# Grouped attention with a score distance of 15 and ScalarE square sums; scan constants made in the stage of the scan's inputs

## The chip, the cores and the metric

The kernel runs on one core of a Trainium2 chip. The metric is the device time of one execution in microseconds (us). Inside the core five engines run their own instruction streams and meet at semaphores: PE (TensorE, matrix products), DVE (VectorE), ACT (ScalarE), POOL (GpSimd) and SP (which starts transfers). Between two stages all engines meet at a barrier, so a stage costs what its longest chain costs.

## The reference, cut to what matters

The model is a decoder of twelve sublayers on 4 batches of 256 tokens, width 256, each followed by a layer norm. Two sublayers are touched. The second one (`_L0_xattn_ref`) is grouped-query attention over 512 keys, with 16 query heads and 4 key heads of 128 elements:

```python
q = _rope(_rms_norm(q, q_norm_w), draft_pos)     # 16 heads x 128
k = _rope(_rms_norm(k, k_norm_w), all_pos)       #  4 heads x 128
# _rms_norm: w * x * rsqrt(mean(x * x over the 128 elements of a head) + 1e-6)
attn = softmax(q @ k^T / sqrt(128));  out = (attn @ v) @ Wo
```

The fourth one (`_L1_attn_ref`) is a selective scan over 512 channels and 16 states:

```python
A = -exp(A_log)                                  # decay rates
h = exp(delta * A) * h + delta * B * x_conv      # for each of 16 states, along time
y = sum over states (h * C) + x_conv * D         # D: the direct term
```

## The kernel before, in words

**Grouped attention** (`gqa`, line 555) is one stage, written as a loop over steps `s` that every engine walks through in the same order. In each step of the first 64 a projection "item" is made: per batch 4 key items, 4 value items and 8 query items, each 128 tokens by 4 heads of 128. PE projects it (L633), ACT copies it out of PSUM (L746). For the 12 items of a batch that are roped, POOL multiplies with the norm weight (L719) and then with the sine (L725), DVE multiplies with the cosine (L817) and forms the two halves of the rotation (L831, L832); ACT squares the item (L753) and DVE sums the squares of each head (L825). PE turns the rotated item (L645) and ACT stores it (L767). DVE takes the mean (L836), ACT the root (L775 for keys, L779 for queries), DVE the reciprocal (L847, L848).

A second chain follows in the same loop at a distance of `LAG` = 19 steps. Its unit is a head `c = s - LAG` of a batch, 64 in all: PE makes the scores (L654), DVE the row maxima (L853) and the bias (L856), ACT the exponentials with their sums (L786), DVE the normalised weights (L863), PE turns them (L664), ACT and DVE move them out of PSUM (L804, L890), PE makes the outputs (L676) and their projection (L687). So steps 0 to 18 have items alone, steps 19 to 63 both, steps 64 to 82 heads alone. In a step PE goes through: scores of `c`, projection of item `s`, one turned item, outputs of `c-2`, projection of output `c-3`, turned weights of `c-1`. ACT goes through: a root where one is due, the exponentials of `c`, the copy of item `s`, the square of item `s-1`, the store of a turned item, the two copies for outputs and weights. Scores of head `c` wait for the exponentials of head `c-1` (one PSUM buffer for each of the two token tiles).

The reciprocal roots of a batch's queries lie in `rq` [128, 2, 16] and are made at once, for all 16 heads, in step 3 of the next 16 steps (in step 19 for the first batch), just ahead of the first head that needs them.

**The scan** takes two stages. `scan_inputs` (L3536) makes `x_conv`, the gate, `delta` and `dx = delta * x_conv`; ACT starts it with the root of the layer norm that the sublayer before left open (`carry.root`, L3824) and the first tap of the convolution (L3631). `selective_scan` (L1047) then goes over 128 units (2 halves of the tokens, 16 states, 4 channel tiles): POOL makes the input `u` (L1090, three buffers), ACT the decay `exp(delta * A)` into PSUM (L1100), DVE the scan (L1194), PE turns it (L1132), ACT weights it with C (L1108), PE sums it (L1143). Ahead of the first unit this stage makes its constants: DVE clears both decay buffers (L1183), ACT takes `exp(A_log)` (L1111), DVE negates it (L1185) and makes four diagonal blocks of D (`skip`, L1187), which PE multiplies with `x_conv` first (L1137).

## Time and profile before

| what | value |
| --- | --- |
| time, median of 3 runs (lowest, highest) | 1808.68 us (1806.48, 1812.26) |
| the profiled execution: its time, its span | 1811.86 us, 1810.0 us |
| busy: PE, DVE, ACT, POOL | 84%, 72%, 57%, 32% of the span |
| grouped attention, from its first projection to its last output projection | 140 to 632 us |
| scan inputs; scan | 680 to 737 us; 737 to 900 us |
| mean granted clock of PE | 0.874 of full speed |

All times in the rows count from the start of the span. A PE row in the timeline ends when its last matrix product has left the array, some 0.16 us after the next may start; the pace of PE is read from start to start. The bracket at the end of a row gives the idle time of its engine just before it and what ended it.

### The profile page before, as it was taken

What the parts mean: (1) busy time and instruction counts of PE and PEld (TensorE: products, weight loads), DVE (VectorE), ACT (ScalarE), POOL (GpSimd) and SP (SyncE); (2) the same over time, 40 slices, a digit from 0 to 9 for tenths busy, and PEclk for the clock granted to TensorE, in tenths of its full rate; (3) what the DMA queues carried; (4) which work ended last, traced back from release to release, by engine and by line L of the source; (5) the groups of instructions that cost most, each with busy time, mean ns of one, the idle gap of its engine ahead of it and who ended that gap; (6) DMA issues with size and microseconds to landing.
All of it is one profiled execution on the core that took longest, in us unless ns stands there. A gap on an engine that the chain in (4) does not pass through costs nothing. (4 is left out here: it accounts for less than half of the span.)

```text
span 1810.0 us, 26507 instructions
## 1 busy us (share of the span) xinstructions
PE 1517.5 (84%) x9125; PEld 922.6 (51%) x9125; DVE 1311.1 (72%) x2660; ACT 1036.3 (57%) x2067; POOL 582.7 (32%) x511
## 2 busy tenths in 40 slices
PE   7958899999999999789879879874999888547935
PEld 3643466666677764476763346752222345235613
DVE  3766867677676545799968659638999867775787
ACT  2113556556564424699947758526998833616835
POOL 0205543132220000699835030014991000334530
PEclk9979999999999989899999889996555579867958
DMA  5000000000000011011126340026999910010000
GB/s 229 27 5 30 1 0 1 1 1 1 1 1 1 1 49 42 25 59 48 36 53 110 70 93 2 27 104 151 179 182 182 181 35 1 7 69 25 2 1 24
DMA packets 213684, 93.05 MB, mean 51 GB/s; under 512 B 205968, under 2 KB 206992, under 8 KB 211888
## 3 DMA queue, kind: packets, MB, share of 16 engines
q1 hardware_dynamic: 213408, 90.97, 22.4%
q8 instruction: 74, 1.21, 0.3%
q14 instruction: 58, 0.48, 0.1%
q10 hardware_dynamic: 144, 0.40, 0.1%
HBM read 39.36 MB, written 1.11 MB: 22 GB/s over the span
## 5 line engine op out<-in xcount | busy, mean ns | idle before, releaser
L1090 POOL TENSOR_TENSOR ss_u<-dx,b_rows 128x512 f32<-128x512 f32 x128 | 158.1, 1329 | 219.6 <-POOLq L195 215.7
L786 ACT ACTIVATE gq_p<-gq_s,gq_bias,gq_rq 128x512 f32<-128x512 f32 x128 | 98.5, 773 | 119.3 <-DVE gq_bias L856 119.2
L2234 ACT ACTIVATE qc_p<-qc_s,qc_bias,sq 128x1024 int16<-128x1024 f32 x128 | 154.1, 1204 | 18.9 <-DVE qc_bias L2200 7.3
L719 POOL TENSOR_TENSOR gq_xw<-gq_x,weights 128x512 f32<-128x512 f32 x48 | 67.9, 1414 | 294.8 <-ACT gq_x L746 294.1
L2198 DVE TENSOR_REDUCE qc_mx<-qc_s 128x1 f32<-128x1024 f32 x128 | 155.5, 1215 | 3.9 <-PE qc_s L2133 3.7
L1194 DVE TENSOR_TENSOR_SCAN ss_h<-ss_decay,ss_u 128x512 f32<-128x512 f32 x128 | 153.0, 1218 | 3.5 <-PE ss_ht L1132 0.7
L2133 PE MATMUL qc_s<-kT,qT 64*128 64x512 bf16 x256 | 130.8, 617 | 11.5 <-ACT qc_p L2234 6.7
L654 PE MATMUL gq_s<-gq_KT,gq_QT 128*128 128x512 f32 x256 | 122.0, 599 | 3.6 <-ACT gq_p L786 3.6
L676 PE MATMUL gq_o<-gq_pT,gq_V 128*128 128x256 f32 x512 | 121.2, 379 | 1.4 <-DVE gq_pT L890 1.4
L853 DVE TENSOR_REDUCE gq_mx<-gq_s 128x1 f32<-128x512 f32 x128 | 88.2, 691 | 43.9 <-PE gq_s L654 43.5
L890 DVE COPY gq_pT<-gq_t 128x512 f32<-128x512 f32 x64 | 44.3, 692 | 86.6 <-PE gq_t L664 86.6
L676 PEld LDWEIGHTS gq_o<-gq_pT,gq_V 128*128 128x128 f32 x512 | 94.3, 190 | 24.3 <-issue 12.5
L1132 PE MATMUL ss_ht<-consts,ss_h 128*128 128x128 f32 x512 | 82.5, 284 | 15.8 <-ACT ss_hc L1108 7.5
L1100 ACT ACTIVATE ss_decay<-delta,ss_A 128x510 f32<-128x510 f32 x128 | 91.0, 712 | 7.7 <-DVE ss_h L1194 6.5
L633 PE MATMUL gq_item<-weights,XT 128*128 128x512 f32 x192 | 91.4, 597 | 4.1 <-ACT gq_x L746 2.1
L2143 PEld LDWEIGHTS qc_o<-vi,qc_pT 128*128 128x128 f16 x1024 | 37.8, 106 | 109.1 <-DMA qc_pT<-qc_p 73.1
L1108 ACT ACTIVATE ss_hc<-ss_ht,bct 128x512 f32<-128x512 f32 x128 | 89.2, 697 | 5.4 <-PE ss_ht L1132 5.4
L1143 PE MATMUL ss_acc<-consts,ss_hc 128*128 128x128 f32 x512 | 76.8, 273 | 0.0
L1132 PEld LDWEIGHTS ss_ht<-consts,ss_h 128*128 128x128 f32 x512 | 54.0, 141 | 44.2 <-ACT ss_hc L1108 31.0
L1382 ACT ACTIVATE bc_w<-bc_s 128x512 f32<-128x512 f32 x128 | 66.2, 599 | 14.5 <-PE bc_s L1304 13.8
L804 ACT COPY gq_pT<-gq_t 128x512 f32<-128x512 f32 x64 | 37.6, 588 | 58.9 <-PE gq_t L664 58.9
L956 POOL TENSOR_SCALAR ta_low<-weights,ta_down 128x512 bf16<-128x512 f32 x36 | 56.9, 1582 | 39.1 <-DVE mc_o L3103 26.7
(631 smaller groups left out, 3716.6 us busy)
## 6 DMA issues: line engine op xcount, KB each, us to landing
b_rows<-b_rows SPq DMA_DIRECT2D x16, 512.0 KB, 3.7
weights<-in_weights SPq DMA_DIRECT2D x1, 6152.0 KB, 18.3
weights<-in_weights SPq DMA_DIRECT2D x1, 5248.0 KB, 17.1
weights<-in_weights SPq DMA_DIRECT2D x1, 3072.0 KB, 10.2
weights<-in_weights SPq DMA_DIRECT2D x2, 1155.0 KB, 6.2
weights<-in_weights SPq DMA_DIRECT2D x1, 2156.0 KB, 7.4
qc_pT<-qc_p SPq DMA_TRANSPOSE x128, 3.3
weights<-in_weights SPq DMA_DIRECT2D x1, 1410.0 KB, 9.0
```

What stands on the lines that cost most here:

```text
L633: last = nc.tensor.matmul(pj[:, :], src[:, k, t * P:t * P + P], w[:, k, :], start=(k == 0), stop=(k == 1))
L654: nc.tensor.matmul(sc[t][:, :], QT[:, u, t * P:t * P + P], KT[b % 2][:, u // 4, :], start=True, stop=True).then_inc(scored, 1)
L676: last = nc.tensor.matmul(po[:, :], V[b % 2][:, k, u // 4 * P:u // 4 * P + P], prT[c % 2][:, k, :], start=(k == 0), stop=(k == 3))
L786: nc.scalar.activation(pr[c % 2][:, t, :], sc[t][:, :], ACT.Exp, bias=bias[:, c, t:t + 1], scale=rq[b % 2][:, t, u:u + 1], accum_out=sm[:, ...
L1090: nc.gpsimd.tensor_tensor(u_in[i % 3][:, :], dx[:, m, hf * HT:hf * HT + HT], rows.rows[c % 2][:, n % rows.NEACH, :], ALU.mult).then_inc(in ...
L1100: nc.scalar.activation(decay[i % 2][:, :, 1:S], dv[:, :, 1:S], ACT.Exp, scale=A[:, m, n:n + 1]).then_inc(decayed, 1)
L1108: nc.scalar.activation(hc[k % 3][:, :], ht[k % 2][:, :], ACT.Identity, scale=bct[:, 4 * hf + t, NS + n:NS + n + 1]).then_inc(weighted, 1)
L1132: last = nc.tensor.transpose(ht[k % 2][:, m * P:m * P + P], h[group % 2][:, m, t * P:t * P + P], g.ident)
L1194: nc.vector.tensor_tensor_scan(h[group % 2][:, m, :], decay[i % 2][:].rearrange("p b t -> p (b t)"), u_in[i % 3][:, :], 0.0, ALU.mult, ALU ...
L2133: last = nc.tensor.matmul(sc[u % 3][:, n * 512:n * 512 + 512], qT[e, t, h // 2, :], kT[e, 4 * n:4 * n + 4, h // 2, :], start=True, stop=True)
L2198: nc.vector.tensor_reduce(mx[:, i:i + 1], sc[i % 3][:, :], AX.X, ALU.max, negate=True).then_inc(maxed, 1)
L2234: nc.scalar.activation(pi[i % R][:, :], sc[i % 3][:, :], ACT.Exp, bias=bias[:, i:i + 1], scale=sq[:, t, h:h + 1], accum_out=sm[:, i:i + 1] ...
```

## The change

- `LAG` goes from 19 to 15.
- ACT squares an item in four instructions of one head each, with the sum of each head as a second output written straight into `rk` or `rq`; the sums on DVE (L825) go. The buffer of the squares is reused at once.
- The queries' roots are made in two parts: heads 0 to 3 (mean in step 12, root in step 13, reciprocal and scale in step 14 of a batch's 16 steps) and heads 4 to 15 (steps 1, 2 and 3 of the next 16, as before). There are three roots in a batch instead of two.
- `A` and `skip` are made in `scan_inputs`: ACT takes `exp(A_log)` as its first instruction there, ahead of `carry.root`; DVE negates and makes the four blocks after its convolutions, ahead of `dx`.
- The scan clears only the first column of each decay row instead of both buffers whole.

```diff
-    LAG = 19
+    LAG = 15
...
             def square_item(n):
-                r = roped(n)[1]
+                b, r, kt, t, hg = roped(n)
                 nc.scalar.wait_ge(copied, n + 1)
                 if r >= 1:
-                    nc.scalar.wait_ge(reduced, r)
-                nc.scalar.activation(sq[:, :], x[r % 2][:, :], ACT.Square).then_inc(squared, 1)
+                    nc.scalar.wait_ge(squared, r)
+                if kt == 0 and b >= 2:
+                    nc.scalar.wait_ge(scaled, 4 * (b - 1))
+                if t == 0 and hg == 0 and b >= 2:
+                    nc.scalar.wait_ge(biased, 16 * (b - 1))
+                for h in range(4):
+                    to = rk[b % 2][:, kt, h:h + 1] if kt is not None else rq[b % 2][:, t, 4 * hg + h:4 * hg + h + 1]
+                    last = nc.scalar.activation(sq[:, h * P:h * P + P], x[r % 2][:, h * P:h * P + P], ACT.Square, accum_out=to)
+                last.then_inc(squared, 1)
...
+                    if s % 16 == 13 and s < N:
+                        r = rq[s // 16 % 2][:, :, 0:4]
+                        act.wait_ge(mean, 3 * (s // 16) + 2)
+                        nc.scalar.activation(r, r, ACT.Sqrt).then_inc(root, 1)
                     if s % 16 == 2 and 16 < s < N + 16:
                         b = s // 16 - 1
-                        act.wait_ge(mean, 2 * b + 2)
-                        nc.scalar.activation(rq[b % 2][:], rq[b % 2][:], ACT.Sqrt).then_inc(root, 1)
+                        r = rq[b % 2][:, :, 4:16]
+                        act.wait_ge(mean, 3 * b + 3)
+                        nc.scalar.activation(r, r, ACT.Sqrt).then_inc(root, 1)
...
-                    dve.wait_ge(squared, r + 1)
-                    if b >= 2 and n % 16 == 8:
-
-                        dve.wait_ge(exped, 32 * (b - 1))
-                    dst = rk[b % 2][:, kt, :] if kt is not None else rq[b % 2][:, t, 4 * hg:4 * hg + 4]
-                    nc.vector.tensor_reduce(dst, heads(sq), AX.X, ALU.add).then_inc(reduced, 1)
...
+                    if j == 14 and s < N:
+                        query_scale(rq[b % 2][:, :, 0:4], 3 * b + 2)
                     if j == 3 and 16 < s < N + 16:
...
+                        query_scale(rq[(b - 1) % 2][:, :, 4:16], 3 * b)
...
+                    if j == 12 and s < N:
+                        mean_square(rq[b % 2][:, :, 0:4], 12 * b + 6)
...
-                nc.scalar.activation(A[:], W("alog", CT), ACT.Exp).then_inc(aexp, 1)
-                act.wait_ge(aneg, 1)
                 act.wait_ge(zeroed, 2)
                 decays(0)
...
-                pe.wait_ge(skips, CT)
...
-                    nc.vector.memset(x[:], 0.0).then_inc(zeroed, 1)
-                dve.wait_ge(aexp, 1)
-                nc.vector.tensor_scalar(A[:], A[:], -1.0, None, ALU.mult).then_inc(aneg, 1)
-                for m in range(CT):
-                    nc.vector.tensor_scalar(skip[:, m, :], g.ident, W("dd")[:, m:m + 1], None, ALU.mult).then_inc(skips, 1)
+                    nc.vector.memset(x[:, :, 0:1], 0.0).then_inc(zeroed, 1)
...
+                nc.scalar.activation(A[:], W("alog", CT), ACT.Exp).then_inc(aexp, 1)
                 carry.root()
...
                     convolve(i // CT, i % CT)
+                dve.wait_ge(aexp, 1)
+                nc.vector.tensor_scalar(A[:], A[:], -1.0, None, ALU.mult).then_inc(aneg, 1)
+                for m in range(CT):
+                    nc.vector.tensor_scalar(skip[:, m, :], g.ident, W("dd")[:, m:m + 1], None, ALU.mult).then_inc(skips, 1)
```

On DVE, the instructions that lead to the first row maxima of the attention. Before, from the mean of the first batch's queries on (`gq_cos` to `gq_rot` is one item's rotation, `gq_mx` the maxima, `gq_rq` the reciprocal roots):

```order
L836 TENSOR_SCALAR gq_rq_121<-gq_rq_121 128x32
L817 TENSOR_TENSOR gq_cos<-gq_xw_106,cos 128x512
L825 TENSOR_REDUCE gq_rk_124<-gq_sq 128x4
L831 TENSOR_TENSOR gq_rot_112<-gq_cos,gq_sin_110 128x4x64
L832 TENSOR_TENSOR gq_rot_112<-gq_cos,gq_sin_110 128x4x64
L847 RECIPROCAL gq_rq_121<-gq_rq_121 128x32
L848 TENSOR_SCALAR gq_rq_121<-gq_rq_121 128x32
L853 TENSOR_REDUCE gq_mx<-gq_s_98 128x1
L853 TENSOR_REDUCE gq_mx<-gq_s_99 128x1
```

Before, thirteen rotations stand ahead of the first maxima. On DVE after, the same place, from the mean of the first four query heads on:

```order
L842 TENSOR_SCALAR gq_rq_121<-gq_rq_121 128x2x4
L829 TENSOR_TENSOR gq_cos<-gq_xw_107,cos 128x512
L837 TENSOR_TENSOR gq_rot_115<-gq_cos,gq_sin_111 128x4x64
L838 TENSOR_TENSOR gq_rot_115<-gq_cos,gq_sin_111 128x4x64
L846 RECIPROCAL gq_rq_121<-gq_rq_121 128x2x4
L847 TENSOR_SCALAR gq_rq_121<-gq_rq_121 128x2x4
L829 TENSOR_TENSOR gq_cos<-gq_xw_106,cos 128x512
L837 TENSOR_TENSOR gq_rot_112<-gq_cos,gq_sin_110 128x4x64
L838 TENSOR_TENSOR gq_rot_112<-gq_cos,gq_sin_110 128x4x64
L862 TENSOR_REDUCE gq_mx<-gq_s_98 128x1
L862 TENSOR_REDUCE gq_mx<-gq_s_99 128x1
```

After, nine rotations stand ahead of them and no sum of squares; the next four rotations come between the maxima of heads 0 to 3.

On ACT at the start of `scan_inputs`, before (`mv` is the root of the open layer norm, `xc` first the convolution's first tap, then its silu):

```order
L3824 ACTIVATE mv<-mv 128x4
L3631 ACTIVATE xc<-si_x_165,weights 128x512
L3631 ACTIVATE xc<-si_x_166,weights 128x512
L3636 ACT_TABLE_LOAD
L3636 ACTIVATE xc<-xc 128x512
```

The same place on ACT after:

```order
L3660 ACT_TABLE_LOAD
L3660 ACTIVATE A<-weights 128x64
L3834 ACT_TABLE_LOAD
L3834 ACTIVATE mv<-mv 128x4
L3634 ACTIVATE xc<-si_x_167,weights 128x512
L3634 ACTIVATE xc<-si_x_168,weights 128x512
L3639 ACT_TABLE_LOAD
```

Two table loads and one exponential have moved ahead of the root and the first tap.

On DVE at the start of the scan, before (`ss_h` is the scan itself):

```order
L1183 MEMSET ss_decay_184 128x512
L1183 MEMSET ss_decay_185 128x512
L1185 TENSOR_SCALAR ss_A<-ss_A 128x64
L1187 TENSOR_SCALAR ss_skip<-consts,weights 128x128 x4
L1194 SCALAR_TENSOR_TENSOR ss_h_179<-ss_decay_184,ss_u_176 128x512
```

The same place on DVE after, with the end of `scan_inputs` ahead of it:

```order
L3706 TENSOR_SCALAR A<-A 128x64
L3708 TENSOR_SCALAR skip<-consts,weights 128x128 x4
L3697 TENSOR_TENSOR dx<-delta,xc 128x512 x8
L195 UNCONDITIONAL_BRANCH
L1182 UNCONDITIONAL_BRANCH
L1190 MEMSET ss_decay_184 128x2
L1190 MEMSET ss_decay_185 128x2
L1197 SCALAR_TENSOR_TENSOR ss_h_179<-ss_decay_184,ss_u_176 128x512
```

Five instructions have moved over the barrier, and two small clears are left ahead of the first scan.

## Rows read from the trace of the kernel before

**Rows 1.** Busy times: stretch, length, PE, PEld, DVE, ACT, POOL, PEclk, DMA share, GB/s.

```profile
197.02:223.94 26.92, 23.27 (x82) 13.23 (x81) 21.74 (x46) 17.64 (x35) 8.50 (x6) 0.94 0.00 1
223.94:520.92 296.98, 296.98 (x1278) 201.84 (x1277) 204.65 (x440) 167.83 (x362) 94.66 (x67) 1.00 0.00 1
```

**Rows 2.** Timeline of PE, one late step: start, duration, instructions, idle before.

```profile
471.27 1.88 PE L633 MATMUL gq_item<-weights,XT 128*128 128x512 f32 x4
472.99 0.60 PE L645 MATMUL gq_item_t<-consts,gq_rot 128*128 128x128 f32 x4
473.42 1.89 PE L676 MATMUL gq_o<-gq_pT,gq_V 128*128 128x256 f32 x8
475.15 1.03 PE L687 MATMUL gq_y<-weights,gq_ot 128*128 128x256 f32 x4
476.01 1.04 PE L664 MATMUL gq_t<-consts,gq_p 128*128 128x128 f32 x8
476.89 1.88 PE L654 MATMUL gq_s<-gq_KT,gq_QT 128*128 128x512 f32 x4
```

**Rows 3.** Timeline of PE, from item 15 to the second head's scores.

```profile
183.26 1.92 PE L633 MATMUL gq_item<-weights,XT 128*128 128x512 f32 x4
...
197.02 1.88 PE L654 MATMUL gq_s<-gq_KT,gq_QT 128*128 128x512 f32 x4
...
204.70 3.40 PE L654 MATMUL gq_s<-gq_KT,gq_QT 128*128 128x512 f32 x4 [3.65 <-ACT gq_p L786]
```

**Rows 4.** Timeline of DVE, one item's rotation in the opening.

```profile
176.72 0.69 DVE L817 TENSOR_TENSOR gq_cos<-gq_xw,cos 128x512 f32<-128x512 f32 x1
177.33 0.68 DVE L825 TENSOR_REDUCE gq_rq<-gq_sq 128x4 f32<-128x512 f32 x1
177.93 0.90 DVE L831 TENSOR_TENSOR gq_rot<-gq_cos,gq_sin 128x256 f32<-128x256 f32 x1
178.75 1.31 DVE L832 TENSOR_TENSOR gq_rot<-gq_cos,gq_sin 128x256 f32<-128x256 f32 x1
180.16 0.69 DVE L817 TENSOR_TENSOR gq_cos<-gq_xw,cos 128x512 f32<-128x512 f32 x1
```

**Rows 5.** Timeline of POOL over the same rotation.

```profile
176.76 1.78 POOL L725 TENSOR_TENSOR gq_sin<-gq_xw,sin 128x512 f32<-128x512 f32 x1 [0.76 <-DVE gq_rot L832]
178.50 1.27 POOL L719 TENSOR_TENSOR gq_xw<-gq_x,weights 128x512 f32<-128x512 f32 x1
```

**Rows 6.** Timeline of ACT: a square, the second exponential of head 0.

```profile
168.39 0.63 ACT L753 ACTIVATE gq_sq<-gq_x 128x512 f32<-128x512 f32 x1
...
204.46 0.77 ACT L786 ACTIVATE gq_p<-gq_s,gq_bias,gq_rq 128x512 f32<-128x512 f32 x1
205.12 0.20 ACT L786 ACTIVATION_READ_ACCUMULATOR gq_p<-gq_s,gq_bias,gq_rq 128x1 f32 x1
```

**Rows 7.** Timeline of ACT, a step with a root between exponentials.

```profile
305.04 1.28 ACT L779 ACT_TABLE_LOAD   x1
...
307.88 0.78 ACT L786 ACTIVATE gq_p<-gq_s,gq_bias,gq_rq 128x512 f32<-128x512 f32 x1
```

**Rows 8.** Timeline of ACT, first tap in the scan's inputs; start of the scan.

```profile
682.20 0.69 ACT L3631 ACTIVATE xc<-si_x,weights 128x512 f32<-128x512 f32 x1 [1.17 <-PE si_x L3565]
...
737.07 1.28 ACT L1111 ACT_TABLE_LOAD   x1 [1.22 <-PEq L195]
738.37 0.26 ACT L1111 ACTIVATE ss_A<-weights 128x64 f32<-128x64 f32 x1
739.80 1.30 ACT L1100 ACTIVATE ss_decay<-delta,ss_A 128x510 f32<-128x510 f32 x2 [1.18 <-DVE ss_A L1185]
```

**Rows 9.** Timeline of PE in the scan's inputs.

```profile
680.21 7.11 PE L3565 MATMUL si_x<-XT,weights 128*128 128x512 f32 x16 [1.30 <-PEq L195]
...
694.98 1.98 PE L3574 MATMUL si_z<-XT,weights 128*128 128x512 f32 x4 [0.36 <-ACT zs L3640]
```

**Rows 10.** Timeline of DVE, first scans.

```profile
741.53 8.08 DVE L1194 TENSOR_TENSOR_SCAN ss_h<-ss_decay,ss_u 128x512 f32<-128x512 f32 x7
```

**Rows 11.** Timeline of POOL at the start of the scan.

```profile
737.24 3.71 POOL L1090 TENSOR_TENSOR ss_u<-dx,b_rows 128x512 f32<-128x512 f32 x3 [215.69 <-POOLq L195]
...
742.82 13.81 POOL L1090 TENSOR_TENSOR ss_u<-dx,b_rows 128x512 f32<-128x512 f32 x11 [1.88 <-DVE ss_h L1194]
```

More of the change, by code:

```diff
@@ L611, in turned_item @@
             return n if 0 <= n < N else None
-        with stage(g, "gq_proj gq_copied gq_weighted gq_sine gq_cosine gq_squared gq_reduced gq_rotated gq_mean "
+        with stage(g, "gq_proj gq_copied gq_weighted gq_sine gq_cosine gq_squared gq_rotated gq_mean "
                       "gq_root gq_scaled gq_item_turned gq_item_stored gq_chain gq_scored gq_max gq_bias gq_exp "
@@ L616, in gqa @@
                       "gq_lower gq_made") as (
-                block, proj, copied, weighted, sine, cosine, squared, reduced, rotated, mean, root, scaled,
+                block, proj, copied, weighted, sine, cosine, squared, rotated, mean, root, scaled,
                 item_turned, item_stored, chain, scored, maxed, biased, exped, recip, normed, turned, evac_a,
@@ L834, in mean_square, with query_scale @@
                 def mean_square(x, count):
-                    dve.wait_ge(reduced, count)
-                    nc.vector.tensor_scalar(x[:], x[:], 1.0 / 128, 1e-6, ALU.mult, ALU.add).then_inc(mean, 1)
+                    dve.wait_ge(squared, count)
+                    nc.vector.tensor_scalar(x, x, 1.0 / 128, 1e-6, ALU.mult, ALU.add).then_inc(mean, 1)
+                def query_scale(x, count):
+                    dve.wait_ge(root, count)
+                    link(nc.vector.reciprocal(x, x))
+                    link(nc.vector.tensor_scalar(x, x, SCALE, None, ALU.mult))
                 ternary.thresholds(g.lanes.sums[:, :], link)
@@ L1037, in L1_attn, with selective_scan @@
         bct = sb("bct", [P, NT, 32])
+        A, skip = sb("A", [P, 4, 16]), sb("skip", [P, 4, P])
         rows = RowsAhead(g, ctx)
-        scan_inputs(g, W, xc, zs, delta, dx, bct, rows)
-        selective_scan(g, W, delta, dx, xc, rows, bct, zs, weights)
-def selective_scan(g, W, delta, dx, xc, rows, bct, zs, weights_at):
+        scan_inputs(g, W, xc, zs, delta, dx, bct, rows, A, skip)
+        selective_scan(g, W, delta, dx, xc, rows, bct, zs, A, skip, weights)
+def selective_scan(g, W, delta, dx, xc, rows, bct, zs, A, skip, weights_at):
     nc = g.nc
@@ L1067, in selective_scan @@
         acc = [pb(f"ss_acc{i}", [P, HT]) for i in range(4)]
-        with stage(g, "ss_aexp ss_aneg ss_zeroed ss_skips ss_decayed ss_input ss_state ss_turned ss_weighted "
+        with stage(g, "ss_zeroed ss_decayed ss_input ss_state ss_turned ss_weighted "
                       "ss_summed ss_gated " + Finish.NAMES) as (
-                block, aexp, aneg, zeroed, skips, decayed, input_ready, state, turned, weighted, summed, gated, *sems):
+                block, zeroed, decayed, input_ready, state, turned, weighted, summed, gated, *sems):
             fin = Finish(g, ctx, sems, [x[:].rearrange("p b t -> p (b t)") for x in decay], ht)
@@ L3533, in read, with scan_inputs @@
         nc.sync.dma_start(self.rows[c % 2][:], src).then_inc((g.rows_even, g.rows_odd)[c % 2], 16)
-def scan_inputs(g, W, xc, zs, delta, dx, bct, rows):
+def scan_inputs(g, W, xc, zs, delta, dx, bct, rows, A, skip):
     nc = g.nc
@@ L3553, in scan_inputs @@
         FEW = 2 + CT + CT
-        with stage(g, "si_xproduct si_tap si_conv si_silu si_zproduct si_zstored si_mproduct si_mstored si_dx " + Carry.NAMES) as (
-                block, xproduct, tap, conv, silud, zproduct, zstored, mproduct, mstored, dx_made, *sems):
+        with stage(g, "si_xproduct si_tap si_conv si_silu si_zproduct si_zstored si_mproduct si_mstored si_dx si_aexp si_aneg si_skips " + Carry.NAMES) as (
+                block, xproduct, tap, conv, silud, zproduct, zstored, mproduct, mstored, dx_made, aexp, aneg, skips, *sems):
             carry = Carry(g, sems, [mps[0][:, :], mps[1][:, :]])
```

16 lines of the change are left out of this document (6 added, 10 removed).

## The prediction, made before the changed kernel was run

> **What bounds the kernel now.** I read the busy times by stretch first, then the timelines of PE, DVE, POOL and ACT at the places that the change touches. In the attention stage PE is the bound from the fifth head on: in the 297 us from 223.94 to 520.92 it is busy for all 296.98, at full granted clock [rows 1]. One late step with all its parts shows the prices from start to start: projection 1.72, turned item 0.43, outputs 1.73, their projection 0.86, turned weights 0.88 [rows 2]; scores have the projection's form and take the same 1.72, so a full step is 7.34 us. Such work cannot be saved by this change, which removes no matrix product. Only time in which PE stands still can be, and that is in the opening. From the start of item 15 to the first scores four steps take 13.76 us [rows 3], 3.44 each, and hold one projection and one turned item each, 2.15 us of work: 5.15 us of the 13.76 are idle. Then comes a ramp, 197.02 to 223.94, 26.92 us [rows 1]. By the prices it holds four scores and four projections (13.76), one turned item (0.43), two outputs (3.46), one output projection (0.86) and three turned weights (2.64), 21.15 together: 5.8 us idle or at the lower clock (the granted clock is 0.94 there), 3.65 of them the wait of the second scores for the first exponential [rows 3].
>
> What sets the 3.44 us of the opening is DVE and POOL together. In one rotation DVE's second half-rotation runs from 178.75 to 180.06 [rows 4], that is 0.3 us past the end of POOL's multiplication (178.50 to 179.77) [rows 5]; its first half ends 0.3 us past POOL's sine (178.54); and the sine, which began beside DVE's cosine, took 1.78. So multiplications with two inputs on the two engines go one after the other. The sum of squares (177.33, 0.68) lies beside the sine and does not wait [rows 4, 5].
>
> In the scan POOL is the bound: it makes 11 inputs in 13.81 us without a pause, 1.255 each, while DVE needs 8.08 for seven scans, 1.154 each [rows 10, 11]. At its start POOL fills its three buffers and then stands still for 1.88 us until the first scan, which starts at 741.53, has freed one [rows 10, 11].
>
> **The change, part by part.** *The shorter distance.* Four steps that held items alone now hold scores too. Their 5.15 us of idle time go: the work on PE is the same, and the four heads come out of the pure head steps at the end, where PE has as little idle time as in the middle. **-5.2 us**.
>
> *The ramp.* The rotations of items 13 to 16, which stood ahead of the first maxima on DVE, now stand between the maxima of heads 0 to 3. Steps 15 to 18 give PE 22.4 us of work (eight products of 1.72, four turned items, two outputs, one projection, three turned weights). DVE has 3.44 for a rotation while POOL competes, plus its softmax work, but POOL's next multiplication now waits for an item that ACT copies behind the exponentials, so it comes later and collides less. I expect the first stall again, since the chain maximum, bias, exponential is as long as it was, and less idle time after it. The trace of before does not show such steps. Bounds: the whole stall of 3.65 goes, or a second one like it comes [rows 3]. I take **-1.5**, a little under half of the stall, because the small reciprocal for four heads is ready one rotation ahead.
>
> *Sums on DVE removed.* In the opening they lie beside POOL's sine, so nothing comes of it; later DVE is not the bound (204.65 busy of 296.98) [rows 1]. Zero; if PE were ever freed, this would be a reserve.
>
> *Squares with sums on ACT.* A square of 512 columns takes 0.63; an exponential with its sum 0.77, its read of 0.20 mostly beside the next instruction [rows 6]. Four squares of 128 columns with four reads cost at least 0.63 and at most four times 0.77, 3.1 us; I take 1.8, between them, as each has a quarter of the columns but its own start and read. ACT is busy for 167.83 us in the 41 steps from 223.94 to 520.92 [rows 1], 4.1 a step of 7.24 on average. 1.2 more in three of four steps gives 5.3 at most, the upper bound 6.6. It hides under PE in either case. The squares stand ahead of the store of a turned item and of the two copies for the outputs; PE needs those only in its next step, after 3.4 us of scores and projection. In the opening ACT has a copy, the squares and a store, near 2.8 us in a 3.44 us step: hidden too. Zero.
>
> *A third root per batch.* It stands between exponentials, so each adds two table loads. One such set, from 305.04 to the exponential at 307.88, is 2.84 us [rows 7]. The order has 11 loads for exponentials instead of 7, four sets more. They fall in step 13 of the later batches and step 2 of the first: 5.3 + 2.84 is 0.8 over the step of 7.34, and the next step has 2 us to take it up; exponentials may end a step later than they begin. ACT waits there for DVE's mean, with exponentials queued behind the root, but that mean is done before DVE reaches the maxima that the exponentials need anyway. Zero; if the cover fails, up to 0.8 for each of four, 3.2.
>
> *Scan inputs.* ACT now loads a table (1.28), takes the exponential (0.26) and loads the table of the root (1.28) [rows 8]: 2.8 us. It can begin with the stage, at 680.2 [rows 9]; root and first tap then come at about 683.2 instead of 682.20 [rows 8]. The tap heads the convolutions on DVE, and the gates behind them on ACT hold PE: at 694.98 PE has waited 0.36 for one [rows 9]. So the delay reaches PE's stream: **+1.0 us**, bounds 0 (if all of it fell into ACT's pause of 1.17) and 2.8. The Trainium skill ("ScalarE: Activation LUTs", What ACT_TABLE_LOAD costs) counts about 2.66 us for every switch of tables, as a load of 1.28 and a drain of 1.38. The set of rows 7 has room for two loads, a root and nothing more, so the trace has 1.3 for a switch here; by the page this term would be an estimated 3.8. The small products on DVE (negation, four blocks) come where DVE waits for `delta`: zero.
>
> *Start of the scan.* The first decay, at 739.80, needed the negated rates, and the first scan came at 741.53 behind the blocks [rows 8, 10]. Now ACT's decay can start at 738.4, when the table is loaded, and the scan at 739.1, 2.4 us earlier. Its end at 740.3 is ahead of POOL's third input (737.24 + 3.71 = 740.95) [rows 11], so POOL does not stop: 1.88 us, and since POOL is the bound to the end, **-1.9 us**; bounds 0 and -2.4. What is late next is POOL itself, at 1.255 per input.
>
> **The sum.** -5.2 - 1.5 + 1.0 - 1.9 = -7.6 us against the profiled execution of 1811.86 us, whose span is 1810.0. That execution lies 3.2 us over the median of the three runs; the terms are differences, so I take them off the median: 1808.68 - 7.6 = **1801.1 us**, -0.42%. About 0.3%, 5.4 us, is what a measurement of this kernel can tell from no change; that is a time under 1803.3.
>
> **The rivals.** *The stall moves with the scores.* In steps 15 to 18 DVE has both the rotations, 3.44 each with POOL in the way, and the softmax of four heads; if it falls behind, PE waits a second time as at 204.70, and its clock falls again. For it: DVE was the engine that came late in the ramp of before. Against it: the copies behind the exponentials thin POOL out. The price is a second 3.65 instead of the gain of 1.5: -5.2 + 3.65 - 0.9 = -2.4, **1806.3 us**.
>
> *The scan's move nets nothing.* The table loads ahead of the root cost their full 2.8, or the first scan still comes too late for POOL. The time is 1.8 to 1.9 us longer than forecast, **1803.0 us**. Against it: the barrier leaves ACT idle there before. The page's price of a switch belongs here.
>
> *ACT becomes the bound (slower).* In the joint steps ACT's work without squares is 4.1 less three quarters of 0.63, 3.6 us a step. It exceeds the average step of 7.24 when an item's squares take over 3.6, that is 0.9 us for each head. The row of an exponential with its read, one after the other without overlap, is 0.77 + 0.20 [rows 6], just over that point. At 1.1 each the excess is 0.8 us in some 36 joint items, 29 us, **1830 us**; the gain of 7.6 is used up at about 0.95 each. Against it: 128 columns instead of 512.
>
> **How the numbers follow.** Forecast 0.60, moved stall 0.26, scan nets nothing 0.09, ACT bound 0.05. The forecast's own range goes from 1797.8, with the stall gone (-3.65 instead of -1.5) and the scan at -2.4 with a delay of 0.4, to 1803.5. The range that should hold the time 8 times in 10 goes from 1797.5 to 1806.8: it takes in the moved stall and leaves ACT as the bound out. Faster by over 0.3%: nearly all of the forecast and some of the third case, 0.60; within: 0.35, the moved stall and the rest; slower: 0.05.
>
> **What would show it.** In the profile after: the first scores near 184 instead of 197.02, the second scores some 14 us earlier than 204.70, and PE without a pause from the third or fourth head on. ACT's squares in groups of four near 0.45 each, DVE's rotations in the opening still 3.44 apart (if they come faster, the sums did cost time there and the gain is larger). The first tap about 1.0 us later after the start of its stage; the first scan 1.9 us after POOL's first input instead of 4.3, and no pause behind POOL's third. Wrong would be PE waiting in the middle of the attention for exponentials or stores, or a second wait of over 3 us in the ramp.

## The result and the profile after

The changed kernel takes **1794.79 us** (median of 5 runs, 1789.52 to 1795.77) beside 1808.68 us before: a ratio of 0.9922, with an interval from 0.9903 to 0.9942. That is faster by 13.9 us, where -7.6 us was forecast, and below the predicted range, which began at 1797.5. Two more measurements of the changed kernel gave ratios of 0.9941 and 0.9924 (e4 and e11, below); over all 17 of its runs and the 24 of the two copies of the kernel before, the means are 1794.1 and 1807.1, a difference of 13.0 us.

The profiled execution has a span of 1792.3 us (1810.0 before) and a time of 1794.15 us.

Busy times of the kernel after, the stretches that answer to [rows 1]: from the first scores to the fifth, then the 297 us from there.

```profile
181.13:207.97 26.84, 24.39 (x94) 14.60 (x93) 20.77 (x43) 22.17 (x73) 12.39 (x12) 0.94 0.01 2
207.97:504.95 296.98, 296.98 (x1270) 201.29 (x1269) 196.52 (x418) 189.92 (x572) 79.65 (x63) 1.00 0.00 1
```

PE is again busy for the whole of the middle. ACT has grown from 167.83 to 189.92 us, 4.6 us in a step of 7.24, and stays hidden.

Timelines of PE: the start of item 1 before; then, after, the same item and the stretch around the first scores, to be read against [rows 3].

```profile
144.60 1.99 PE L633 MATMUL gq_item<-weights,CT 128*128 128x512 f32 x4 [0.68 <-ACT gq_x L746]
```

```profile
142.72 1.99 PE L633 MATMUL gq_item<-weights,CT 128*128 128x512 f32 x4 [0.68 <-ACT gq_x L746]
...
178.88 1.99 PE L633 MATMUL gq_item<-weights,XT 128*128 128x512 f32 x4 [1.80 <-ACT gq_x L746]
180.70 0.60 PE L645 MATMUL gq_item_t<-consts,gq_rot 128*128 128x128 f32 x4
181.13 1.88 PE L654 MATMUL gq_s<-gq_KT,gq_QT 128*128 128x512 f32 x4
...
187.62 3.63 PE L654 MATMUL gq_s<-gq_KT,gq_QT 128*128 128x512 f32 x4 [2.45 <-ACT gq_p L798]
...
207.97 1.88 PE L654 MATMUL gq_s<-gq_KT,gq_QT 128*128 128x512 f32 x4
```

From the start of item 1 (142.72) the first scores come after 38.41 us; before it was 197.02 - 144.60 = 52.42. The second scores wait 2.45 us where they waited 3.65, and again take nearly double their time, at the lower clock (0.51 of full speed over 187.62 to 191.08). After them no row of the ramp shows a wait.

Timelines of DVE and of ACT after, in the opening: two rotations, the first maxima and the halves of the rotation behind them; the small root of step 13 with the copy and the first squares behind it.

```profile
174.69 0.69 DVE L829 TENSOR_TENSOR gq_cos<-gq_xw,cos 128x512 f32<-128x512 f32 x1
175.42 1.38 DVE L837 TENSOR_TENSOR gq_rot<-gq_cos,gq_sin 128x256 f32<-128x256 f32 x1
176.72 1.31 DVE L838 TENSOR_TENSOR gq_rot<-gq_cos,gq_sin 128x256 f32<-128x256 f32 x1
...
178.13 0.69 DVE L829 TENSOR_TENSOR gq_cos<-gq_xw,cos 128x512 f32<-128x512 f32 x1
...
185.07 1.27 DVE L862 TENSOR_REDUCE gq_mx<-gq_s 128x1 f32<-128x512 f32 x2
...
187.21 0.42 DVE L837 TENSOR_TENSOR gq_rot<-gq_cos,gq_sin 128x256 f32<-128x256 f32 x1
187.55 0.42 DVE L838 TENSOR_TENSOR gq_rot<-gq_cos,gq_sin 128x256 f32<-128x256 f32 x1
```

```profile
178.14 0.21 ACT L786 ACTIVATE gq_rq<-gq_rq 128x8 f32<-128x8 f32 x1 [1.90 <-DVE gq_rq L842]
178.25 0.57 ACT L746 COPY gq_x<-gq_item 128x512 f32<-128x512 f32 x1
178.72 0.31 ACT L759 ACTIVATE gq_sq<-gq_x 128x128 f32<-128x128 f32 x1
178.93 0.19 ACT L759 ACTIVATION_READ_ACCUMULATOR gq_sq<-gq_x 128x1 f32 x1
179.02 0.30 ACT L759 ACTIVATE gq_sq<-gq_x 128x128 f32<-128x128 f32 x1
```

The rotations still start 3.44 us apart (174.69, 178.13), without a sum of squares between them; the first half-rotation, which took 0.90 behind a sum of 0.68 in [rows 4], now takes 1.38. A square of one head takes 0.30 from start to start, its read lies under the next square, so an item costs 1.2 us.

ACT and PE at the start of the scan's inputs, and POOL, DVE and PE at the start of the scan, after; they answer to [rows 8, 9, 10, 11].

```profile
669.13 5.39 PE L3568 MATMUL si_x<-XT,weights 128*128 128x512 f32 x12 [1.31 <-PEq L195]
...
669.09 1.28 ACT L3660 ACT_TABLE_LOAD   x1 [2.75 <-PEq L195]
670.39 0.26 ACT L3660 ACTIVATE A<-weights 128x64 f32<-128x64 f32 x1
670.66 1.28 ACT L3834 ACT_TABLE_LOAD   x1
671.95 0.21 ACT L3834 ACTIVATE mv<-mv 128x4 f32<-128x4 f32 x1
672.07 1.46 ACT L3634 ACTIVATE xc<-si_x,weights 128x512 f32<-128x512 f32 x2
...
727.10 18.49 POOL L1100 TENSOR_TENSOR ss_u<-dx,b_rows 128x512 f32<-128x512 f32 x15 [193.94 <-POOLq L195]
...
729.00 16.61 DVE L1197 TENSOR_TENSOR_SCAN ss_h<-ss_decay,ss_u 128x512 f32<-128x512 f32 x14 [1.92 <-ACT ss_decay L1110]
...
726.95 3.67 PE L1145 MATMUL ss_acc<-xc,skip 128*128 128x512 f32 x8 [1.98 <-PEq L195]
```

The stage starts at 669.13, so the first tap comes 2.94 us into it; before it was 682.20 - 680.21 = 1.99. The first scan comes 1.90 us after POOL's first input (4.29 before), and POOL makes its first 15 inputs without a pause.

Where the time went, stretch by stretch, in three profiles each of the kernel before and of the changed kernel (the first profile, then the copies); the rest of the feed-forward, left out, takes 19.6 us in all six:

| stretch (us) | before | after | mean difference |
| --- | --- | --- | --- |
| attention, item 1's projection to the last outputs | 483.03, 483.01, 483.74 | 475.81, 474.89, 474.89 | -8.1 |
| from there to the feed-forward | 13.73, 13.73, 13.74 | 13.74, 13.59, 13.54 | -0.1 |
| feed-forward, first products | 19.24, 19.25, 19.65 | 17.25, 17.24, 17.24 | -2.1 |
| scan inputs, start to the product behind the gate of [rows 9] | 14.77, 14.77, 14.76 | 15.69, 15.69, 15.69 | +0.9 |
| from there to the output projection's last group | 219.83, 219.84, 219.48 | 217.69, 217.71, 217.65 | -2.0 |
| that group, to the next stage | 10.70, 10.70, 10.70 | 9.02, 9.02, 9.01 | -1.7 |
| from there to the end | 884.5, 877.3, 878.2 | 880.8, 880.5, 880.7 | +0.7 |

The first six differences add up to -13.1 us, against -13.0 between the means of all runs. So close an agreement is in part luck: the three spans differ by only 11.3 us in the mean, because the untouched stretches at the start (up to item 1, +1.2) and at the end (+0.7) vary from execution to execution, and the profiled executions of both copies of the kernel before were the shortest of their twelve. Two of the six differences, -2.1 and -1.7, lie in code that the change does not touch. The last stretch is not touched either, and its 884.5 is most of the 9 us by which the span of the first profile of before (1810.0) exceeds those of the two copies (1801.0 and 1801.1).

### The profile page after: what moved, and what is told of

It reads as the page before. It is cut to its first block and busy times, and to the rows that moved or that the text cites. A ratio compares the mean times of both kernels' runs of the same rounds, so it can differ in the third digit from the quotient of the medians.

```text
span 1792.3 us, 26822 instructions
## 1 busy us (share of the span) xinstructions
PE 1505.7 (84%) x9125; PEld 920.0 (51%) x9125; DVE 1291.4 (72%) x2624; ACT 1076.8 (60%) x2417; POOL 568.3 (32%) x511
## 5 line engine op out<-in xcount | busy, mean ns | idle before, releaser
L719 POOL TENSOR_TENSOR gq_xw<-gq_x,weights 128x512 f32<-128x512 f32 x48 | 54.9, 1144 | 321.2 <-ACT gq_x L746 319.8
L1110 ACT ACTIVATE ss_decay<-delta,A 128x510 f32<-128x510 f32 x128 | 88.7, 694 | 5.4 <-DVE ss_h L1197 5.4
L1385 ACT ACTIVATE bc_w<-bc_s 128x512 f32<-128x512 f32 x128 | 66.2, 600 | 14.6 <-PE bc_s L1307 13.9
L2652 POOL TENSOR_TENSOR dm_bv<-dm_b,dm_v 128x512 f32<-128x512 f32 x4 | 5.8, 1452 | 194.0 <-ACT dm_v L2614 194.0
```

What stands on the lines that cost most here:

```text
L1110: nc.scalar.activation(decay[i % 2][:, :, 1:S], dv[:, :, 1:S], ACT.Exp, scale=A[:, m, n:n + 1]).then_inc(decayed, 1)
```

## The experiments

All times below are medians, with the ratio to the kernel before in the same session. The sessions' medians of the kernel before are 1807.14 (e1 to e4), 1806.45 (e5 to e8) and 1808.24 us (e9 to e12).

**e1 to e4: the two parts apart, with copies of both kernels.** e1 is the kernel before, e4 the changed one. e2 has the attention's part alone, e3 the scan's part alone:

```diff
(e2)
-    LAG = 19
+    LAG = 15
... with the squares on ACT and the root in two parts
(e3)
-                    nc.vector.memset(x[:], 0.0).then_inc(zeroed, 1)
+                    nc.vector.memset(x[:, :, 0:1], 0.0).then_inc(zeroed, 1)
... with A and skip made in scan_inputs
```

> The kernel before, unchanged, run and profiled once more. In the two profiles at hand the stages whose code did not change differ too: the attention's first product took 3.59 us before and 1.96 after, the feed-forward's first products 19.40 and 17.41, the scan's output projection 8.85 and 7.17, and the last 190 us of the span give another 3.4. Theory A (chance): these follow the state of PE's clock in one execution; this second profile of the same kernel will show some of the shorter figures and lie several us from 1810.0 in span, while the time stays within 0.2% of the kernel before. Theory B (the change sets it): the second profile repeats 3.59, 19.4 and 8.85 within 0.2 us, and its span is 1808 to 1811.

> The attention's part of the change alone; the scan as before. By the two profiles the attention gives 7.4 us (9.1 with the warm start of its first product). Theory A: 7.4 us off, ratio 0.996; stages behind the attention keep their durations but for a clock state that differs by chance. Theory B: the shift changes the clock of later stages as well, and this kernel takes most of the 13.9 us, ratio 0.993 to 0.994.

> The scan's part alone; the attention as before. By the two profiles: first tap 1.0 us later, scan 2.1 us shorter, net -1.2 us, ratio 0.9993 (theory A). Theory B: the stages behind the scan change their clock because PE is busy or idle at other places at the scan's start and end; 3 to 5 us off, ratio 0.997 to 0.998.

> The changed kernel, run again beside the others. Its ratio should repeat 0.992 (0.9903 to 0.9942). Theory A: its profile shows the attention 7.4 us shorter again, but the unchanged stages (17.41, 7.17, the last 190 us) move by one or two us either way. Theory B: they repeat within 0.2 us.

| run | median (lowest, highest) | ratio, interval | attention | feed-forward, first products | scan inputs + scan | last group |
| --- | --- | --- | --- | --- | --- | --- |
| e1 | 1807.09 (1802.92, 1810.17) | 1.0001 [0.9989, 1.0013] | 483.01 | 19.25 | 234.61 | 10.70 |
| e2 | 1799.39 (1796.09, 1800.48) | 0.9957 [0.9940, 0.9973] | 475.82 | 17.24 | 234.39 | 10.70 |
| e3 | 1806.03 (1802.82, 1807.45) | 0.9990 [0.9977, 1.0002] | 482.97 | 19.29 | 233.38 | 9.02 |
| e4 | 1796.60 (1790.82, 1798.70) | 0.9941 [0.9921, 0.9961] | 474.89 | 17.24 | 233.40 | 9.02 |

The feed-forward's first products and the last group repeated in e1 and in e4, as their theory B said; the span of e1 (1801.0) did not, as theory A said. By time e2 and e3 gave what their theories A expected (ratios of 0.996 and 0.9993). By their traces each gave more, -9.4 and -2.9 us, since untouched code behind each part changed its clock, as theory B said; both sums lie within the intervals of the times, which cannot decide between them.

The parts do not touch each other's stage. Here the feed-forward got shorter with the attention's part, the last group with the scan's part. The attention's own 0.9 us between e2 and e4 is the second scores: in e4 they waited as long and kept the full clock.

Timeline of PE in e4, the second scores.

```profile
187.10 1.96 PE L654 MATMUL gq_s<-gq_KT,gq_QT 128*128 128x512 f32 x4 [2.46 <-ACT gq_p L798]
```

**e5: everything but the distance.**

```diff
-    LAG = 15
+    LAG = 19
```

> The whole change with only the score distance set back to 19. Theory A (the gain in the attention is the 5.15 us of idle time of four steps, plus a ramp with less idle time, and both come from the distance): from item 1's projection to the last outputs the stage is 483 us again, against 475.8 with the distance of 15, and the squares on ScalarE and the third root cost and give nothing. The time lies 5 to 7 us over that of the changed kernel, near 1801 to 1803. Theory B (the sums off VectorE give a part of it): the stage stays 1.5 us or more under 483 us. On the clock: if the feed-forward's first products after this layer norm (19.40 us in every profile of a kernel with the old attention, 17.41 with the new one) take the length that the shorter distance gives them, they are at 19.4 here and the time is 2 us longer still, 7 to 9 us over the changed kernel; if it hangs on the squares or on the root, they stay at 17.4. The output projection behind the scan stays at 7.17, since the scan part is in.

Measured: 1804.73 us (1801.72 to 1807.63), ratio 0.9988 [0.9975, 1.0000], the time of e3 within its interval; the attention takes 483.08 us and the feed-forward's first products 19.26. So the distance carries the attention's gain, and the feed-forward's with it; the squares, the split root and the scan's part, which are all in e5, give the attention nothing at 19. The time is some 10 us over that of the changed kernel, where 7 to 9 was expected with the feed-forward at 19.4.

Timeline of PE in e5: the first and second scores and the projection between them.

```profile
195.45 1.88 PE L654 MATMUL gq_s<-gq_KT,gq_QT 128*128 128x512 f32 x4
199.21 1.99 PE L633 MATMUL gq_item<-weights,XT 128*128 128x512 f32 x4 [1.87 <-ACT gq_x L746]
...
205.78 3.37 PE L654 MATMUL gq_s<-gq_KT,gq_QT 128*128 128x512 f32 x4 [4.15 <-ACT gq_p L798]
```

The sums off DVE do one thing here: ACT's square no longer waits for DVE's sum of the item before, so PE and ACT run ahead and the first scores come 49.84 us after item 1 instead of 52.42. It is lost at once: the projection behind them waits 1.87 us and the second scores 4.15, and the ramp takes 29.55 us instead of 26.92: DVE with POOL still needs 3.44 us for each rotation, and the first maxima stand behind the same thirteen.

Busy times in the kernel before, in the changed kernel and in e5: the layer norm's products ahead of the feed-forward, and the first stretches of 4 us in it (the number behind POOL's is the granted clock).

```profile
636.76:641.36 4.60, 3.68 (x16) 3.31 (x17) 1.24 (x4) 2.35 (x4) 0.00 (x0) 0.50 0.00 0
641.36:645.36 4.00, 4.00 (x5) 1.82 (x6) 0.32 (x2) 0.21 (x1) 0.00 (x0) 0.50 0.78 276
645.36:649.36 4.00, 4.00 (x10) 1.71 (x9) 1.37 (x2) 1.56 (x3) 0.00 (x0) 1.00 0.64 276
```

```profile
627.67:632.27 4.60, 3.67 (x16) 3.30 (x17) 1.25 (x4) 2.34 (x4) 0.00 (x0) 0.60 0.00 0
632.27:636.27 4.00, 4.00 (x10) 1.85 (x11) 1.01 (x3) 0.88 (x2) 0.00 (x0) 1.00 0.79 282
```

```profile
637.83:642.43 4.60, 3.68 (x16) 3.31 (x17) 1.25 (x4) 2.35 (x4) 0.00 (x0) 0.50 0.00 0
642.43:646.43 4.00, 4.00 (x5) 1.82 (x6) 0.32 (x2) 0.21 (x1) 0.00 (x0) 0.50 0.77 274
```

**e6: the sums back on DVE.**

```diff
-                for h in range(4):
-                    to = rk[b % 2][:, kt, h:h + 1] if kt is not None else rq[b % 2][:, t, 4 * hg + h:4 * hg + h + 1]
-                    last = nc.scalar.activation(sq[:, h * P:h * P + P], x[r % 2][:, h * P:h * P + P], ACT.Square, accum_out=to)
-                last.then_inc(squared, 1)
+                nc.scalar.activation(sq[:, :], x[r % 2][:, :], ACT.Square).then_inc(squared, 1)
...
+                    nc.vector.tensor_reduce(dst, heads(sq), AX.X, ALU.add).then_inc(reduced, 1)
```

> The whole change with the square of a whole item in one instruction on ScalarE and its sums on VectorE, as before; distance 15 and the three roots stay. Theory A (the sums lay beside POOL's sine and ScalarE hides under TensorE, so this part of the change is worth nothing): rotations in the opening 3.44 us apart as before, the stage within 1 us of 475.8 us, the time within 1.5 us of the changed kernel. Theory B (with four heads' softmax among the rotations of items 13 to 16 VectorE is the engine that comes late in the ramp, and each sum of 0.68 us there costs TensorE): the ramp from the first scores to the fifth is 1.5 to 3 us longer, the time 1.5 to 3 us longer. The feed-forward's first products stay at 17.4 if the distance sets their clock.

Measured: 1796.64 us (1792.65 to 1797.93), ratio 0.9935 [0.9920, 0.9951]. The attention takes 475.20 us, 0.3 more than in e4 and e11, where the second scores kept the full clock too. That is within the 1 us of theory A; the time, 1.85 us over the changed kernel's first median and level with e4's, holds 1.7 us of a slower last group (below). So this part of the change is worth nothing that can be measured, at either distance (e5 for 19). The feed-forward's first products take 17.24, so they do not hang on the squares. The last group behind the scan took 10.71 here, with the scan's code of the changed kernel.

Timeline of PE: that group in the kernel before, in the changed kernel, and in e6.

```profile
914.81 8.85 PE L3735 MATMUL ss_decay<-weights,zs 128*128 128x256 f32 x32 [2.78 <-DVE zs L1180]
```

```profile
902.51 7.17 PE L3745 MATMUL ss_decay<-weights,zs 128*128 128x256 f32 x32 [2.78 <-DVE zs L1187]
```

```profile
906.21 8.85 PE L3743 MATMUL ss_decay<-weights,zs 128*128 128x256 f32 x32 [2.78 <-DVE zs L1185]
```

**e7 and e10: the rates later.** ACT's exponential goes behind the softplus of the first half of the tokens, DVE's five small products between the two halves of `dx`:

```diff
-                nc.scalar.activation(A[:], W("alog", CT), ACT.Exp).then_inc(aexp, 1)
                 carry.root()
...
                 store_steps(0)
+                nc.scalar.activation(A[:], W("alog", CT), ACT.Exp).then_inc(aexp, 1)
                 store_rank(1)
...
+                for m in range(CT):
+                    make_dx(0, m)
                 dve.wait_ge(aexp, 1)
```

> The whole change with the exponential of A_log behind ScalarE's first stage of the scan's inputs instead of ahead of the layer norm's root, and VectorE's negation and four blocks between the two halves of dx. Theory A (the delay of 0.92 us in the scan's inputs is the two table loads ahead of the root, and the scan's gain of 2.14 us does not need them there): the first tap comes as early as in the kernel before, the inputs from stage start to their fourth gate's product are back at 14.77 us or up to 0.3 longer, the way from there to the output projection behind the scan stays within 0.3 us of 217.69, and the time is 0.5 to 1 us under that of the changed kernel, which is less than a measurement can tell. Theory B (the loads only move the delay): TensorE or VectorE waits as long at the new place, and the sum of the two stretches stays at 233.4 us. The output projection behind the scan: 7.17 us if the scan's own form sets its clock, 8.85 if it hangs on the distance between the two stages.

> The kernel of e7 once more, beside the changed kernel in the same session. Theory A of e7 says 0.5 to 1 us under the changed kernel. In its profile the scan's inputs take 14.77 us again. The output projection behind the scan took 7.17 us in five and 8.85 us in two of seven profiles with the scan's new start, and 8.85 us in three of three with the old one. If the level is drawn per execution, either may stand here and in the changed kernel, and the kernel before can show 7.17; if the new start makes it rarer, mostly 7.17 here and 8.85 in the kernel before.

Timeline of ACT in e7, the root and the first tap.

```profile
671.05 0.21 ACT L3835 ACTIVATE mv<-mv 128x4 f32<-128x4 f32 x1 [3.41 <-DVE mv L3828]
672.43 0.69 ACT L3634 ACTIVATE xc<-si_x,weights 128x512 f32<-128x512 f32 x1 [1.17 <-PE si_x L3568]
```

Measured: 1794.55 us, ratio 0.9920 [0.9904, 0.9937], and 1792.52, 0.9914 [0.9898, 0.9931]. The tap comes 2.00 us into the stage again, the inputs take 14.77 and 14.76, the scan 217.78 and 217.70: the gain of the scan stays and the 0.9 us of delay go, as theory A said. In time the gain is below what can be told: 1794.55 and 1792.52 stand beside 1794.79, 1796.60 and 1791.87 of the changed kernel, and the intervals overlap. Both kernels beat the one before.

**e8: a distance of 14**, with the edit of e7 and the reciprocal of heads 4 to 15 one step earlier.

```diff
-    LAG = 15
+    LAG = 14
...
-                    if j == 3 and 16 < s < N + 16:
+                    if j == 2 and 16 < s < N + 16:
```

> The edit of e7 and a distance of 14, with the reciprocal roots of heads 4 to 15 one step earlier. Theory A (each step of distance taken away removes about 1.3 us of idle time in the opening, as four removed 5.15): the stage takes 474.5 us from item 1's projection to the last outputs, the time is 1.5 to 2.5 us under the changed kernel, near 1793. Theory B (the chain from the first four heads' mean over root and reciprocal to the first exponential is late now): the first or second scores wait longer than the 2.45 us of the changed kernel, the gain is eaten and the time within 0.5 us of that of e7. A kernel that beats both if A holds.

Timeline of PE in e8, the first and second scores.

```profile
184.49 3.78 PE L654 MATMUL gq_s<-gq_KT,gq_QT 128*128 128x512 f32 x4 [3.44 <-ACT gq_QT L774]
188.06 2.90 PE L633 MATMUL gq_item<-weights,XT 128*128 128x512 f32 x4
190.80 0.60 PE L645 MATMUL gq_item_t<-consts,gq_rot 128*128 128x128 f32 x4
191.24 1.88 PE L654 MATMUL gq_s<-gq_KT,gq_QT 128*128 128x512 f32 x4
```

Measured: 1796.92 us (1796.04 to 1800.37), ratio 0.9944 [0.9928, 0.9960]; the attention takes 477.24 us, 2.4 more than with 15. The wait of theory B is there, and the time lies 2.4 us over e7, more than its 0.5: the first scores wait 3.44 us for a stored item, which stands on ACT behind the small root and so behind DVE's mean, and lose the clock. From start to start the scores take 3.57 us and the projection 2.74 instead of 1.72 each, so the lower clock alone costs 2.9 us, more than the whole 2.4 of the stage. The last group behind the scan took 10.68 in this profile, 1.7 more. The step from 15 to 14 costs where the four from 19 to 15 gave.

**e9: both waits of the ramp taken on**, on top of e7.

```diff
+                    if s == LAG - 1:
+                        maxima(0)
-                    if 0 <= c < U:
+                    if 0 < c < U:
+                        maxima(c)
... and ACT's root of step 13 behind that step's store
```

> The edit of e7 (rates later), and in the attention two moves: ScalarE takes the small root of step 13 behind the copy, the squares and the store of that step instead of ahead of them, and VectorE takes the maxima of head 0 ahead of the rotation of item 12 instead of behind it. In e7 TensorE stands still for 1.80 us ahead of the projection of item 14, because ScalarE's root waits 1.90 us for VectorE's mean with the copy queued behind it, and 2.45 us ahead of the second scores, because the first maxima come behind a rotation. Theory A (both waits are an order's doing and the ramp has room): both go or shrink below 0.5 us, the stage falls from 474.9 us to between 471.5 and 473.5, the time lies 1.5 to 3 us under that of e7 in the same session. Theory B (VectorE as a whole is late in the ramp): the time gained there comes back as waits for turned items or weights within the next four heads, and the stage is within 0.5 us of 474.9.

Timeline of PE in e9.

```profile
188.13 1.96 PE L654 MATMUL gq_s<-gq_KT,gq_QT 128*128 128x512 f32 x4 [0.75 <-ACT gq_p L794]
...
195.29 1.09 PE L664 MATMUL gq_t<-consts,gq_p 128*128 128x128 f32 x8 [3.05 <-DVE gq_p L877]
```

Measured: 1795.50 us (1794.94 to 1797.21), ratio 0.9939 [0.9924, 0.9954]. The waits of 1.80 and 2.45 us shrink to 0.24 and 0.75, and 3.05 us stand in the next head ahead of its weights: rotations of items 12 and 13 now lie between head 0's maxima and head 1's. The stage takes 474.11 us, 0.8 less than in e10, between the two theories and nearer to B; the time shows none of it and is 3.0 us over that of e10, of which 1.4 stand in the last group (10.43 instead of 9.02). So an order mostly chooses which head waits for the rotations on DVE and POOL; what a faster rotation would give was not run.

**e11 and e12: both kernels once more.**

> The changed kernel once more. Terms that stood in every profile so far add up to -7.2 (attention) -2.0 (feed-forward's first products) +0.9 (scan inputs) -2.1 (scan) = -10.4 us; with the output projection's 1.7 us in every execution it would be -12.1. Theory A (the first measurement of -13.9 held a few us of chance): 10 to 12 us under the kernel before. Theory B (another systematic gain is unseen): 13 us or more under it.

> The kernel before once more. The feed-forward's first products take 19.4 us, as in all four profiles with the distance of 19. The output projection behind the scan: 8.85 us if the scan's old start sets it; 7.17 would show that it is drawn per execution. The stretch from the next stage's first product to the end of the span, which no part of the change touches, was between 877.3 and 884.5 us in the profiles of five kernels; it should fall between these again, and the time within 0.2% of the kernel before.

Measured: e11 1791.87 us (1789.47 to 1797.54), ratio 0.9924 [0.9905, 0.9943]; e12 1807.25 us (1803.01 to 1810.89), ratio 0.9999 [0.9988, 1.0011]. By the ratios the difference is 13.7 us here, with an interval from 10.3 to 17.2 that takes in both theories of e11, and was 10.7 in e4; the sum of the table, 13.1, lies between. In e12 the feed-forward took 19.65 and the last group 10.70 us, and the untouched end of the program 878.2.

## Why the prediction was wrong, point by point

**The failed step is the sum.** It was "-5.2 - 1.5 + 1.0 - 1.9 = -7.6", four terms from the stages that are edited, with code that is not edited put at zero and no reason given for it. Two later stretches of such code did not stay as they were: the feed-forward's first products took 2.1 us less and the output projection's last group 1.7, both because PE ran there at its upper clock instead of the lower. That is 3.8 of the 5.4 us that lie between -7.6 and the -13.0 of the pooled means. The rest is mostly the attention (-8.1 instead of -6.7), where two of three profiles of the changed kernel keep the clock at the second scores, worth 0.9 us. The 0.9 us by which the measured 13.9 exceeds the 13.0 lies within the interval of the first measurement (10.5 to 17.5).

How firm these are: the feed-forward's 2 us are shown to come with the distance. All five profiles with 19 (three of before, e3, e5) have 19.24 to 19.65, all nine with 15 or 14 have 17.24 or 17.25, whatever the squares and the scan do. Why PE comes back to its upper clock before the feed-forward in the one case and 4 us into it in the other, after the same pause of 5.45 us, was not found out. The place in the pause where the clock fell differs: worked out from the mean granted clock of the pause (0.85 before, 0.71 after), 3.8 to 4.7 us into it in the five profiles with 19, and 2.3 to 2.8 or 4.9 to 5.2 in the nine others. Whether that is the reason is not shown.

The cause of the last group's 1.7 us is less firm. Every kernel that was profiled more than once shows one value each time: 10.70 in three profiles of the kernel before, 9.01 or 9.02 in three of the changed one, 9.02 in both of e7 and e10, which are one kernel. But over all kernels, four of four profiles with the scan's old start have 10.70, seven of ten with the new one 9.01 or 9.02, and the three others (e6, e8, e9) 10.43 to 10.71 with the same code of the scan. So, as far as these profiles go, the 1.7 us belong to the changed kernel, but the new start does not by itself fix the level, and what does stays open.

The Trainium skill ("TensorE: Matmul & The Clock Gate", Part 1: The HAM clock gate) says that the number of slow products at a kernel's start changes from run to run. By that the 2.1 and the 1.7 us would come and go between executions of one kernel; the second scores did (3.63, 1.96 and 1.96 us in three profiles of the changed kernel), the feed-forward, but for 0.4 us, and the last group did not.

**The shorter distance**, -5.2, and **the ramp**, -1.5: right in mechanism and nearly in size. Together they were to give 6.7, and the profiled execution gave 483.03 - 475.81 = 7.2. Steps 15 to 18 took 26.84 us for 22.4 of work, 4.4 us idle or at the lower clock, against 5.8 before. The first stall came again (2.45 us) and no second one did, so the rival of the moved stall fell. POOL came late, as forecast: behind the first exponentials it waited 2.23 us for ACT's copy, and the halves of the rotation on DVE took 0.42 each instead of 0.90 and 1.31. e9 shows that most of a stall taken away there comes back one head later.

**Sums on DVE removed**, zero: right in size, by e5 and e6 at both distances. The prediction put it down to POOL's pace, and the rotations are still 3.44 apart. It did not see that PE would run ahead to a longer wait, which changes nothing in the end.

**Squares on ACT**, zero: right, and the size was high: 1.2 us an item instead of 1.8, 0.30 each where the bound of the slower rival lay at 0.9.

**A third root**, zero in the middle of the attention: right, the middle is without a pause. In step 13 of the first batch, where nothing hides it, ACT waits 1.90 us for DVE's mean with the copy behind it, and PE 1.80 for the copy. The prediction argued the cover for the late steps and not for this one. In e9, where most of this wait and of that at the second scores is taken away, the stage is only 0.8 us shorter: the rotations are late.

**Scan inputs**, +1.0: measured +0.92. e7 shows that the loads are the cause. Two loads and an exponential delay the root by less than their 2.82 us, since ACT begins with them as the stage starts. By the price of the Trainium skill ("ScalarE: Activation LUTs", What ACT_TABLE_LOAD costs), 2.66 us for a switch, the prediction had worked out an estimated 3.8; the rows after, where a load of 1.28 is followed by its exponential at once and that by the next load (669.09, 670.39, 670.66), decide against the drain.

**Start of the scan**, -1.9: measured -2.0, with the first scan 1.90 us behind POOL's first input and POOL without a pause. The rival in which the scan's move nets nothing fell.

**The level.** The terms were taken off 1808.68, a median of three; 24 later runs of the kernel before average 1807.1. The range, from 1797.5, was made of the edits' bounds alone. One change of the clock's level in code that is not touched moves about 2 us here, and the untouched end of the program has 877 to 884 us in profiles of the same kernel. The two slow stretches were to be seen beforehand: in the first trace of before the first 4 us of the feed-forward stand at 0.50 of the clock, and the first 2 us of the output projection's last group at 0.56.

## What to carry to other kernels

Go through the untouched stages, too, for stretches at the lower clock behind a pause: a change upstream can move them, so they belong in the range even where nothing is edited. When a wait is taken away from one engine of a pipeline, ask which engine's pace brought it about; here the pace of the rotations stayed, and the wait turned up one head later. A small constant with a table of its own goes where ScalarE is idle within a stage, not ahead of the work that everyone waits for at its start; in e7 and e10 that gave 0.9 us in the trace, too little for the time to tell.

## What was not expected of the hardware

After one and the same wait of 2.45 us on PE, the second scores ran at the lower clock in two profiles (3.63 and 3.64 us) and at the upper one in four (1.95 or 1.96). It went with the start of the stage: in the two profiles the stage's first product had run at the upper clock (1.96 us), in the four at the lower (3.60 to 3.73). So the 0.9 us are no gain of their own; counted from that first product on, the stage takes 478.5 us with slow second scores and 479.2 to 479.3 without in the changed kernel, and the difference to the kernel before stays at 8.0 us. Behind a pause of 2.78 us the output projection ran at either clock as well, but at the same one in all profiles of one kernel. Behind the pauses of 3.64 us or more at the second scores, in all five profiles with the distance of 19, the clock fell each time.

Four squares of 128 columns with their sums cost 1.2 us, where one of 512 columns without sums took 0.63. A read of a sum (0.19) lies under the next square, which starts 0.30 after the one before.
